# Splitting x's first half around an indirect gather, with a spare gather ahead of it

### What is the reference?

```
x: (32, 32, 256)   itok: (32,) in 1..198   weights: (200, 32, 32)
w     = weights[itok]                                # one 32x32 matrix for each batch element
y     = einsum('bct,bcd->bdt', x, w)                 # the mixing
h     = silu(y @ w_gate) * (y @ w_up)                # w_gate, w_up: (256, 1024)
h     = keep the 2 largest of every 4 by |h|, zero the others
out   = x + h @ w_down                               # w_down: (1024, 256)
```

### What does the change do?

The host lays x out as half, 128-column block k, row, group, column, so that each block of a half is a transfer of its own of 256 KB. Ahead of the gather SyncE issues block 0 of the first half and both first gate pieces. When the gather has been sent (the semaphore that GpSimd raises when it has issued it, not when the data is there), it issues block 1 and all later loads. GpSimd first issues a spare gather of 16 rows of `cond` by a constant index of zero, whose result nothing reads; the marks of `own_block` are set by VectorE instead. ScalarE splits both first gate pieces ahead of the mixed blocks.

```diff
         def sync_program(sp):
             sp.dma_start(cond_sb[:], cond).then_inc(cond_in, 16)
 
-            sp.dma_start(x_sb[:, 0:GH, :], x[0]).then_inc(x_in[0], 16)
-            sp.dma_start(raw_w[0][:, 0, 0, 0:2 * P], w_gate[0, 0, 0]).then_inc(first_in[0], 16)
-
-            sp.wait_ge(mix_in[0], 16)
+            sp.dma_start(x_sb[:, 0, 0], x[0, 0]).then_inc(x_first[0], 16)
+            for k in range(KT):
+                sp.dma_start(raw_w[0][:, 0, k, 0:2 * P], w_gate[0, 0, k]).then_inc(first_in[k], 16)
+
+            sp.wait_ge(gather_sent, 2)
             for k in range(1, KT):
-                sp.dma_start(raw_w[0][:, 0, k, 0:2 * P], w_gate[0, 0, k]).then_inc(first_in[k], 16)
+                sp.dma_start(x_sb[:, 0, k], x[0, k]).then_inc(x_first[k], 16)
...
             sp.wait_ge(up_in, 16)
-            sp.dma_start(x_sb[:, GH:NG, :], x[1]).then_inc(x_in[1], 16)
+            sp.dma_start(x_sb[:, 1], x[1].rearrange("k p i t -> p k i t")).then_inc(x_second, 16)
...
         def gpsimd_program(pool):
-            nc.gpsimd.memset(own_block[:], 0.0).then_inc(blocks_marked, 1)
-            pool.wait_ge(blocks_marked, 1)
-            for b in range(NB):
-                nc.gpsimd.memset(own_block[b * C:(b + 1) * C, b % PAIRED:b % PAIRED + 1], 1.0).then_inc(blocks_marked, 1)
+            nc.gpsimd.indirect_dma_start(
+                out=spare_sb[:], out_offset=None, in_=cond,
+                in_offset=bass.IndirectOffsetOnAxis(ap=zeros.bitcast(i32), axis=0),
+                engine_sem=gather_sent,
+            ).then_inc(spare_in, 16)
             pool.wait_ge(rows_done, 1)
...
             nc.scalar.activation(silu[:, 0, 0:2], ones[:, 0:2], ACT.Silu).then_inc(table_loaded, 1)
-            high_weights(0)
-            high_y(*Y_PIECES[0])
-            high_y(*Y_PIECES[1])
-            for i in range(1, LATER):
+            for k in range(KT):
+                high_weights(k)
+            for k in range(KT):
+                high_y(*Y_PIECES[k])
+            for i in range(KT, LATER):
                 high_weights(i)
...
+            nc.vector.memset(own_block[:], 0.0).then_inc(blocks_marked, 1)
+            dve.wait_ge(blocks_marked, 1)
+            for b in range(NB):
+                nc.vector.memset(own_block[b * C:(b + 1) * C, b % PAIRED:b % PAIRED + 1], 1.0).then_inc(blocks_marked, 1)
             dve.wait_ge(cond_in, 16)
...
                 pe.wait_ge(transposed, 1)
-                pe.wait_ge(x_in[0], 16)
+                pe.wait_ge(x_first[0], 16)
...
             def mixing_by_pairs(half, first=0):
-                pe.wait_ge(x_in[half], 16)
+                pe.wait_ge(x_first[first] if half == 0 else x_second, 16)
...
-        "x": x.reshape(NH, B // NB // NH, NB, C, T).transpose(0, 2, 3, 1, 4).reshape(NH, P, B // NB // NH, T),
+        "x": x.reshape(NH, B // NB // NH, NB, C, T // P, P).transpose(0, 4, 2, 3, 1, 5).reshape(NH, T // P, P, -1, P),
```

More of the change, by code:

```diff
@@ L21, in adaln_ffn @@
     ACT = mybir.ActivationFunctionType
-    P = 128
     i32 = mybir.dt.int32
-    _, _, GH, T = x.shape
-    NH = 2
+    NH, KT, P, GH, _ = x.shape
+    T = KT * P
     NG = NH * GH
@@ L31, in adaln_ffn @@
     B = NB * NG
-    KT = T // P
     TH = B * D // NH
@@ L55, in sem @@
             return ctx.enter_context(nc.semaphore(name))
-        x_sb = sb("x_sb", [P, NG, T], f32)
+        x_sb = sb("x_sb", [P, NH, KT, GH, P], f32)
         cond_sb = sb("cond_sb", [P, 2 * NH], i32)
         rows_sb = sb("rows_sb", [P, NH], i32)
+        spare_sb = sb("spare_sb", [16, 2 * NH], i32)
         raw_w = [sb("gate_raw", [P, NQ, KT, M * P], f32), sb("up_raw", [P, NQ, KT, M * P], f32)]
@@ L70, in adaln_ffn @@
         a_even = sb("a_even", [P, M, TH], f32)
-        a = [a_even[:], x_sb.rearrange("p g t -> p (g t)").rearrange("p (j t) -> p j t", j=M)]
+        a = [a_even[:], x_sb.rearrange("p f k i t -> p (f k i t)").rearrange("p (j t) -> p j t", j=M)]
         xt_sb = raw_w[0].rearrange("p q k n -> p (q k n)").rearrange("p (k t) -> p k t", k=KT)
@@ L107, in adaln_ffn @@
         cond_in = sem("cond_in")
-        x_in = [sem(f"x_in{i}") for i in range(NH)]
+        x_first = [sem(f"x_first{k}") for k in range(KT)]
+        x_second = sem("x_second")
         up_in = sem("up_in")
@@ L114, in adaln_ffn @@
         gather_sent = sem("gather_sent")
+        spare_in = sem("spare_in")
         mix_in = [sem(f"mix_in{i}") for i in range(NH)]
@@ L147, in adaln_ffn @@
         ones = nc.const_aps.tensor_like(1.0, banks[:, 0], bf16)
+        zeros = nc.const_aps.tensor_like(0.0, rows_sb[0:16, 0:1].bitcast(f32), f32)
         def gate_bank(n):
@@ L251, in gpsimd_program @@
                     low_h(u, j, end)
+            pool.wait_ge(spare_in, 16)
         def scalar_program(act):
@@ L561, in mixing_by_batch @@
                             rows = slice(b * C, (b + 1) * C)
-                            last = nc.tensor.matmul(banks[cols, b, g * D:(g + 1) * D], x_sb[rows, g, cols],
+                            last = nc.tensor.matmul(banks[cols, b, g * D:(g + 1) * D], x_sb[rows, 0, 0, g, cols],
                                                     mix_w[rows, g, 0], start=True, stop=True)
@@ L582, in mixing_by_pairs @@
                                 last = nc.tensor.matmul(
-                                    y_banks[t, r, cols], x_sb[rows, g, k * P + strip * R:k * P + (strip + 1) * R],
+                                    y_banks[t, r, cols], x_sb[rows, half, k, i, t],
                                     mix_diag[rows, g].rearrange("p b d -> p (b d)"),
```

### What did one profiled run look like?

The page is one execution under the profiler, slowest core; times in us unless marked ns, Lnnn a source line. Parts: engine busy times, 40 slices in busy tenths (PEclk is TensorE's granted clock), DMA queues, the critical chain, the costliest instruction groups (busy, mean ns, idle before and its releaser), DMA issues.

```text
span 77.0 us, 1205 instructions
## 1 busy us (share of the span) xinstructions
PE 72.5 (94%) x466; PEld 58.1 (75%) x466; DVE 61.9 (80%) x92; ACT 41.6 (54%) x62; POOL 8.1 (11%) x17
## 2 busy tenths in 40 slices
PE   5958999999999999999999999999999999999970
PEld 2317788878888888888888888888888888888860
DVE  0008835949999999899999979999999999996380
ACT  6122708399741763898997589698380401730000
POOL 3560000000000040000804000006100000000000
PEclk9999999999999999999999999999999999999999
DMA  0835978998660007700399990003994000002434
GB/s 1 246 129 167 315 262 260 315 406 213 238 243 17 0 0 140 132 0 0 68 202 202 181 168 9 4 0 68 204 185 87 0 0 0 0 0 92 181 136 136
DMA packets 4565, 9.64 MB, mean 125 GB/s; under 512 B 560, under 2 KB 2864, under 8 KB 4304
## 3 DMA queue, kind: packets, MB, share of 16 engines
q1 hardware_dynamic: 3488, 6.16, 23.4%
q0 software_dynamic: 928, 3.28, 22.3%
q10 hardware_dynamic: 144, 0.13, 0.5%
HBM read 5.38 MB, written 1.05 MB: 83 GB/s over the span
## 4 chain that ended last, share of the span: by engine, by line
PE 89%; DMA 6%; DVE 1%; issue 1%
PE banks L597 53%; PE banks L643 28%; PE banks L612 4%; DMA h<-in_table,rows_sb 4%; PE banks L582 2%; DMA cond_sb<-in_cond 2%; PE banks L562 1%; DVE gate_raw L466 1%; DVE h L375 1%; DVE rows_sb L471 0%
## 5 line engine op out<-in xcount | busy, mean ns | idle before, releaser
L597 PE MATMUL banks<-y_hl,up_hl 128*128 128x512 f32 x96 | 24.2, 389 | 0.0
L643 PE MATMUL banks<-h_hl,down_hl 128*128 128x512 f32 (+1 forms) x102 | 22.0, 376 | 0.0
L597 PE MATMUL banks<-y_hl,gate_hl 128*128 128x512 f32 x84 | 21.4, 391 | 0.0
L643 PEld LDWEIGHTS banks<-h_hl,down_hl 128*128 128x128 f32 x102 | 18.5, 188 | 3.6
L597 PEld LDWEIGHTS banks<-y_hl,up_hl 128*128 128x128 f32 x96 | 18.0, 188 | 3.8
L597 PEld LDWEIGHTS banks<-y_hl,gate_hl 128*128 128x128 f32 x84 | 15.7, 188 | 3.3
L269 ACT ACTIVATE silu<-banks 128x512 f32<-128x512 f32 x16 | 9.4, 594 | 7.2 <-PE banks L597 6.8
L415 DVE TENSOR_TENSOR h<-banks,silu 128x512 f32<-128x512 f32 x12 | 8.1, 683 | 0.8 <-ACT silu L269 0.8
L290 ACT ACTIVATE h_hl<-h 128x1024 fp32r<-128x1024 f32 (+1 forms) x8 | 6.7, 842 | 3.9 <-DVE h L451 3.9
L451 DVE SCALAR_TENSOR_TENSOR h<-count,h 128x512 f32<-128x512 bf16 x12 | 7.9, 683 | 0.1
L276 ACT ACTIVATE x_sb<-h 128x512 f32<-128x512 f32 x8 | 4.9, 627 | 1.7 <-DVE h L415 1.7
(11 more groups left out here) (39 smaller groups left out, 61.4 us busy)
## 6 DMA issues: line engine op xcount, KB each, us to landing
h_hl<-h POOLq DMA_DIRECT2D x4, 512.0 KB, 5.8
x_sb<-in_x SPq DMA_DIRECT2D x2, 512.0 KB, 4.2
up_raw<-in_w_up SPq DMA_DIRECT2D x4, 256.0 KB, 4.8
down_raw<-in_w_down SPq DMA_DIRECT2D x1, 1024.0 KB, 7.3
gate_raw<-in_x_t SPq DMA_DIRECT2D x1, 1024.0 KB, 6.6
down_hl<-down_raw POOLq DMA_DIRECT2D x2, 512.0 KB, 4.8
gate_raw<-in_w_gate SPq DMA_DIRECT2D x3, 256.0 KB, 4.6
out<-gate_raw SPq DMA_DIRECT2D x3, 256.0 KB, 2.3
```

What stands on the lines that cost most here:

```text
L597: last = nc.tensor.matmul(dst, w_hl[w][:, s, q, k, j], y_hl[:, m, half, k], start=i == 0, stop=i == len(terms) - 1)
L643: last = nc.tensor.matmul(bank[:, begin:end], down_hl[:, s, q, j, k * P:(k + 1) * P], h_hl[:, u, m, j, begin:end], start=(q, j, m, s) == f ...
```

### How fast was the old version?

| | |
|---|---|
| median of 3 runs | 78.23 us (78.21 to 78.36) |
| the profiled execution | 78.32 us, its span 77.0 us |
| PE busy | 72.5 us (94% of the span) |
| DVE busy | 61.9 us (80%) |
| ACT busy | 41.6 us (54%) |
| POOL busy | 8.1 us (11%) |
| granted TensorE clock | 1.00 of full speed in every stretch of the first 20 us |

### What did the forecast say?

The prediction took the chain of gather issue, landing, VectorE's transpose and TensorE's mixing as the bound; an earlier gather, partly limited by x's later block, summed to 0.23 us off 78.23 us: 78.0 us, with 77.7 to 78.35 us 8 times in 10.

### Did it help?

The kernel needs nearly the same time, 0.3% more.

The changed kernel takes 78.66 us (median of 21 runs, 78.09 to 78.91) against 78.30 us for the kernel before (median of 21 runs beside them, 78.16 to 78.48). The ratio is 1.003, 95% interval 1.0017 to 1.0044: slower by 0.3%, about 0.24 us by the ratio and 0.36 us by the medians. The 21 times fall in two groups: 16 lie between 78.45 and 78.91 us, five between 78.09 and 78.22 us. The profiled execution took 78.72 us, so it is one of the 16; no trace shows one of the five.

The account below looks back on a forecast made before the run.

Parts of the forecast that it names:

- The step that failed: First gather, end of sending to landing: some 1.4 us instead of about 1.57 us, with 512 KB instead of 640 KB ahead.
- the 0.15 us that the sum took for it: First gather's landing: perhaps 0.15 us gained because 512 KB instead of 640 KB is sent ahead of it.
- the first use: GpSimd's first real gather, busy 1.19 us against 1.00 us for the second: a spare one ahead saves 0.19 us.
- The rule that the time moves with the start of the first gate products: TensorE runs almost without a gap from 7.62 us, so the time moves by as much as that start, little else.
- The feared way out: x's late piece shares engines, lands at about 7.5 us, pair mixing starts 0.5 us later: 78.7 us; slower overall had 0.17.
- the 2.6 to 2.9 us that the prediction had estimated: Load of x's block 1, issued at about 4.0 us: lands 2.6 to 2.9 us later, at 6.6 to 6.9 us.
- the forecast had put them: First gates on TensorE: start 0.1 to 0.35 us earlier, after pair mixing starting at 6.65 to 6.9 us.
- The forecast's start of the mixing at 5.8 us: Batch mixing on TensorE: starts at about 5.8 us instead of 6.14 us, ends at about 6.65 us, up to 0.35 us earlier.

### Why was the prediction wrong?

The prediction was 78.0 us, faster, with 77.7 to 78.35 us around it; the measured median is 78.66 us, slower by 0.3%.

**The main cause.** The change issues x's block 1 and the weight loads when the gather has been sent, where the kernel before waited until it had landed. The loads then reach the DMA engines while the gather's last small packets are still to go. In the trace of the changed kernel 31 of its 32 packets are through by 5.25 us, and the last goes after 5.75 us, with SyncE's loads on the engines since about 5.0 us. So VectorE's transpose of the gathered rows starts at 6.12 us instead of 5.64 us, and TensorE, which has only its warm-up to do until then and hardly a gap afterwards, carries the 0.48 us on to the end. With the spare gather alone, and the loads held until the gather had landed, the transpose started at 5.51 us and the kernel took 78.18 us; with block 1 alone sent behind the gather and all other loads held, it started at 6.25 us and the kernel took 78.74 us. With the changed kernel's loads sent 1.26 us later it started at 5.68 us, in one trace. Loads behind the gather are not enough by themselves, though: in the kernel before with only the wait moved from landed to sent, the median was 78.38 us against 78.33 us, and the interval of the ratio, 0.9984 to 1.0036, shows no harm.

**The step that failed.** The prediction gave the gather some 1.4 us from the end of its sending to landing, as the second gather had needed, since less lay ahead of it: 512 KB instead of 640 KB. In the changed kernel it took 2.2 us (3.92 to about 6.1 us), where it had taken 1.57 us before. The prediction looked at what is ahead of the gather and left out what comes behind it. Nor did the smaller amount ahead show a gain where no load came behind: from the end of the sending to the transpose it was 1.59 us in the kernel before and 1.58 us in it with the spare gather alone, both with 640 KB ahead, and 1.76 us in the changed kernel with its loads sent 1.26 us later, with 512 KB ahead. So the 0.15 us that the sum took for it is shown by no run.

**What held.** The spare gather took the first use upon itself: the first real gather was busy 1.00 us instead of 1.19 us, and with the marks on VectorE, and nothing else changed, it was worth about 0.15 us (78.18 us against 78.33 us, ratio 0.9981, interval 0.9964 to 0.9998). Without it the changed kernel's first gather was busy 1.20 us again, and the time was 78.65 us: its gain is gone as soon as a late packet sets the landing. The rule that the time moves with the start of the first gate products held too: in the traces of all nine kernels that start lay between 7.52 and 8.72 us, and the measured time of the same execution was 70.62 to 70.70 us more each time.

**The feared way out was not the one.** The prediction's way to a slower kernel was that block 1 of x lands at 7.5 us, holds up the pair mixing and ends at 78.7 us. That this figure is close to the measured 78.66 us is chance, for block 1 was not late. It took 2.8 us from its issue at 3.95 us, by the DMA view of the changed kernel:

```profile
x_sb<-in_x SPq DMA_DIRECT2D x1, 256.0 KB, 2.8
```

That is about 6.75 us, inside the 2.6 to 2.9 us that the prediction had estimated, and before 7.40 us, when the pair mixing wanted it.

**How a load behind can hold up a transfer ahead.** By the traces the gather counts as landed only after the last of its small packets, so one that is late is enough. The Trainium skill states, in "DMA: Bandwidth & Descriptors", section "Queues, rings and completion order", that a semaphore increment lands only after every earlier write from that engine across its queues, and that an engine switches between queues at whole packets. The trace agrees with a wait of this kind: the lone packet goes after 5.75 us, more than 0.6 us behind the gather's other packets (the last of them before 5.10 us), while the loads of the other queue pass. Which of the two rules it is, no run here tells. Block 1 cut in two halves brought the transpose to 5.77 us in the one trace, but the median only to 78.51 us, against 78.36 us for the kernel before beside it.

**What stays open.** The delay does not strike every execution: five of 21 of the changed kernel took 78.09 to 78.22 us, near the forecast. By those 70.62 to 70.70 us, an estimate, their first gates began at about 7.4 to 7.6 us, near where the forecast had put them (0.1 to 0.35 us ahead of 7.62 us); no trace shows one of them. With only the wait moved in the kernel before, three of ten took over 78.5 us, but so did 7 of 25 of the unchanged kernel beside them, in which SyncE sends nothing behind the gather until it has landed; no trace shows what makes those long. With a gate piece instead of block 1 directly behind the gather, the changed kernel took 78.62 us, so it is not block 1 in particular. What decides whether a packet is caught, and which part of the change beside the earlier loads it takes, was not found. The forecast's start of the mixing at 5.8 us had a limit that it did not count: with the spare gather alone, TensorE's warm-up matmuls ran until 6.06 us in the trace, by the modelled ends.

### What carries over to other kernels?

A small transfer that the critical path waits for can be held up by what is sent behind it before it has landed, and not only by what lies ahead of it: "sent" and "landed" were 1.5 to 2.2 us apart here. In the changed kernel the loads put into that gap cost more than they gave (78.66 us against 78.30 us); with the wait alone moved they neither cost nor gave anything that the runs can tell (78.38 against 78.33 us). When a wait is to be moved from landed to sent, look in the DMA view for the last packet of the transfer, not only for its bytes, and count what will be on the engines then. A spare first use of the gather, in idle time, is worth having, about 0.15 us here.

### What did the runs show of the hardware?

In all nine traces the transpose that waits for the gather started 0.3 to 0.5 us after the gather's last packet: last packet at 5.25 to 5.30 us and transpose at 5.64 us before, 5.75 to 5.80 and 6.12 us after, 6.00 to 6.05 and 6.38 us in the change without its spare gather, 5.05 to 5.10 and 5.51 us with the spare gather alone. Of before and after, the data had passed by 5.25 us; what came late after the change was one small packet; with block 1 alone behind the gather it was four of them. And the first indirect gather of a program was busy 0.2 us longer than the next one of its size (1.19 against 1.00 us before, 1.20 against 1.00 us in the change without its spare gather); with a spare one of 16 rows ahead, busy 1.07 us itself, both real ones took 0.95 to 1.01 us.
